# Reordered squares, Gelus, moments and subband moves in a fused splat and wavelet-convolution kernel

### What is the reference?

```python
def _L0(inp, sigma_x, sigma_y, opacity):       # splat: 48x48 patches, one Gaussian kernel per pixel of a patch
    ...
    out = jnp.einsum('bpc,phw->bchw', colors * opacity, kt)   # kt: shifted 21x21 Gaussians, p = 2304
    return clip(out, 0, 1)                     # patches put back to (B, C, H, W)

def _L1(x, dw_w, dw_b, pw_w, pw_b, cv_w, cv_b):
    t = haar_dwt(x)                            # 4 subbands: (B, 128, 48, 48)
    t = conv2d(t, dw_w, dw_b, groups=128, pad=1)   # depthwise 3x3
    t = conv2d(t, pw_w, pw_b)                  # pointwise 1x1
    t = conv2d(t, cv_w, cv_b, pad=1)           # full 3x3
    return haar_idwt(gelu(t))

x = x + _L0(_gn(x), ...)
x = x + _L1(_gn(x), ...)
```

### What does the change do?

It reorders instructions and adjusts the waits that this needs; no operation is added or dropped. On TensorE the moments of pair 0 stand after splat step 8 of tile 2 instead of step 10; the turns of tile 3's banks 2, 3 and 4 stand one step later each, and bank 2's waits for `var2`, since the moments lie in that bank. The edge product stands ahead of the convolution instead of after its first nine products. ScalarE does the squares of tile 2 ahead of the weights' conversions, the first Gelu directly after tap 0 of image 1, and two of image 1's three high parts after the last Gelu of image 0. VectorE does `gelu_bias` ahead of `depth_lo(0)`, and `image_moments(1)` two taps sooner. In the DMA queue, an odd image's right subbands wait until those of the even image have landed.

```diff
--- before.py
+++ after.py
@@ -299,9 +299,9 @@
 
 
         TURNS_AFTER = {(1, 10): [(2, 0), (2, 1), (2, 2)], (1, 14): [(2, 3)], (2, 2): [(2, 4)],
-                       (2, 5): [(3, 0), (3, 1)], (2, 9): [(3, 2)], (2, 10): [(3, 3)], (2, 11): [(3, 4)]}
+                       (2, 5): [(3, 0), (3, 1)], (2, 10): [(3, 2)], (2, 11): [(3, 3)], (2, 12): [(3, 4)]}
         TURN_WEIGHTS, FUSE_WEIGHTS = (3, 3), (3, 9)
-        MOMENTS, MOMENTS_IN = (2, 10), (0, 3)
+        MOMENTS, MOMENTS_IN = (2, 8), (0, 3)
 
         HI_AFTER = {4: [(0, 1)], 6: [(0, 2)], 8: [(0, 3)], 9: [(1, 0)], 11: [(1, 1), (1, 2)],
                     15: [(1, 3)], 16: [(1, 4)]}
@@ -446,6 +446,8 @@
                     if b >= 2:
 
                         sp.wait_ge((tpad_left, tpad_right)[t % 2], b - 1)
+                    if t % 2 and b % PB:
+                        sp.wait_ge(ht_right[b - 1], 32)
                     for n in range(2):
                         subbands_move(sp, b, t, n)
 
@@ -863,6 +865,8 @@
                                ACT.Copy).then_inc(mid_done, 1)
             clip_low(3, 0)
             normalise_subbands(1)
+            squares(2, 0)
+            squares(2, 1)
             clip_low(3, 1)
             for m, taps in enumerate(W_BANKS):
                 act.wait_ge(fused_done, m + 1)
@@ -876,9 +880,7 @@
             clip_low(3, 4)
             depth_hi(0, [2])
             tap0(1)
-            squares(2, 0)
             gelu_back(0, range(1))
-            squares(2, 1)
             squares(3, 0)
             gelu_back(0, range(1, 2))
             squares(3, 1)
@@ -886,8 +888,9 @@
             act.wait_ge(mom_done, 2)
             act.activation(rmom, bank_mom[1], ACT.Copy).then_inc(mom_copied, 1)
             gelu_back(0, range(3, NG - 1))
-            depth_hi(1)
+            depth_hi(1, [0])
             gelu_back(0, range(NG - 1, NG))
+            depth_hi(1, [1, 2])
             tap0(2)
             gelu_back(1, range(NG - 1))
             depth_hi(2, range(PARTS - 1))
@@ -941,6 +944,8 @@
                     pe.wait_ge(xh_pool, 2)
                 if turned_before(at):
                     pe.wait_ge(xt_lo_done, turned_before(at))
+                if (t, m) == (3, 2):
+                    pe.wait_ge(var2, 1)
                 for s, n in enumerate(bank_chunks(m)):
                     a, j = n // NJ, n % NJ
                     last = pe.transpose(bank_tr[TR_BANK[at]][:, P * s:P * (s + 1)],
@@ -954,7 +959,7 @@
                 pe.wait_ge(negm_done, q + 1)
                 pe.wait_ge(spread_done, PB)
                 if q == 0:
-                    pe.wait_ge(xt_lo_done, 3 * TB + 3)
+                    pe.wait_ge(xt_lo_done, 3 * TB)
                 for b in range(PB):
                     last = pe.matmul(bank_mom[q][:, MOM * b:MOM * (b + 1)], spread[:, P * b:P * (b + 1)],
                                      mom[:, MOM * q:MOM * (q + 1)], start=True, stop=True, skip_group_check=True)
@@ -1109,8 +1114,6 @@
                         pe.wait_ge(mom_copied, 1)
                     o = bank_out[n % 2][:, 0:(r1 - r0) * PATCH].rearrange("p (r c) -> p r c", c=PATCH)
                     for ws, us in ((0, 0), (1, 0), (0, 1)):
-                        if n == 0 and ws:
-                            edge_sums()
                         if us and (b, g) == MOMENTS_IN:
                             pe.wait_ge(gelu_done, n)
                             moments(1)
@@ -1127,7 +1130,7 @@
                                              stop=(t == TAP_ORDER[-1] and us == 1), skip_group_check=True)
                     last.then_inc(cv_done, 1)
 
-            pe.wait_ge(w_hi_done, len(W_BANKS))
+            edge_sums()
             pe.wait_ge(relu_done, TILES * NG - 2)
             for b in range(B):
                 convolve(b)
@@ -1327,8 +1330,6 @@
                 for g in range(PARTS + 1):
                     if g < PARTS:
                         last_tap(b, g)
-                    if (b, g) == (1, 0):
-                        image_moments(1)
                     if g:
                         depth_lo(b, g - 1)
 
@@ -1442,10 +1443,10 @@
             sums(1, 1)
             pixels_lo(2, [4])
             pixels_lo(3, [0])
+            pixels_lo(3, [1])
             full_scales()
-            pixels_lo(3, [1, 2])
             image_moments(0)
-            pixels_lo(3, [3])
+            pixels_lo(3, [2, 3])
             residual(2, 0)
             pixels_lo(3, [4])
             full_weights()
@@ -1456,12 +1457,14 @@
             last_tap(0, 1)
             weights_lo()
             last_tap(0, 2)
+            gelu_bias()
             for g in range(PARTS):
                 depth_lo(0, g)
-            gelu_bias()
             residual(3, 0)
             residual(3, 1)
-            depthwise(1)
+            depthwise(1, 1, TAPS - 2)
+            image_moments(1)
+            depthwise(1, TAPS - 2)
             finish_depth(1)
             depthwise(2)
             finish_depth(2)
```

### What does the profiler show before the change?

One profiled execution on the slowest core, in us unless ns is written; L12 is line 12 of the kernel. 1 busy time (PEld: TensorE's weight loads), 2 busy tenths in 40 slices (PEclk: granted clock), 3 DMA queues, 4 the chain that ended last, 5 costly groups with the idle time before them and its releaser, 6 DMA issues.

```text
span 224.6 us, 3449 instructions
## 1 busy us (share of the span) xinstructions
PE 197.1 (88%) x1329; PEld 127.6 (57%) x1329; DVE 187.8 (84%) x240; ACT 118.7 (53%) x225; POOL 114.9 (51%) x82
## 2 busy tenths in 40 slices
PE   1005999899999999999996999999969999999991
PEld 1003788678888888877643455444534445544460
DVE  2987959994989966999999999599997999715864
ACT  2485679613778649233669853862268222732230
POOL 0498979954250054000019996619995999015000
PEclk9999999999999999999999999999999999999999
DMA  6999700000007630000000299999638694993476
GB/s 146 224 247 210 179 3 0 0 3 12 4 18 207 114 96 3 0 3 0 0 0 4 25 231 194 240 182 224 141 93 183 161 196 81 209 171 83 105 184 158
DMA packets 12036, 24.34 MB, mean 108 GB/s; under 512 B 5602, under 2 KB 6772, under 8 KB 10996
## 3 DMA queue, kind: packets, MB, share of 16 engines
q1 hardware_dynamic: 8756, 19.48, 39.4%
q10 hardware_dynamic: 3264, 4.65, 9.4%
HBM read 5.84 MB, written 4.72 MB: 47 GB/s over the span
## 4 chain that ended last, share of the span: by engine, by line
PE 47%; DVE 37%; DMA 4%; ACT 3%; POOL 2%; issue 2%; SPq 2%; DVEq 0%; ACTq 0%; POOLq 0%
PE psum L1124 23%; PE psum L978 21%; DVE psum L1299 18%; DVE acc L1299 10%; DMA x_sb<-in_x_dram 4%; PE psum L946 3%; DVE x_sb L1204 2%; DVE xt_u L1322 2%; SPq L436 1%; DVE x_sb L1365 1%; DVE small L1159 1%; DVE ht L1184 1%; DVE xt_u L1193 1%; ACT kt L799 1%; ACT xt_u L779 1%
## 5 line engine op out<-in xcount | busy, mean ns | idle before, releaser
L1124 PE MATMUL psum<-xt_u,cv_t 128*128 128x480 f16 (+1 forms) x540 | 104.6, 356 | 3.4 <-ACT kt L799 1.7
L1124 PEld LDWEIGHTS psum<-xt_u,cv_t 128*128 128x128 f16 x540 | 52.5, 98 | 54.6 <-issue 2.8
L978 PE MATMUL psum<-kt,xt_u 128*128 128x280 f16 (+13 forms) x648 | 75.7, 276 | 1.1 <-ACT r_sb L728 0.7
L978 PEld LDWEIGHTS psum<-kt,xt_u 128*128 128x128 f16 x648 | 60.1, 99 | 15.2 <-DVE xt_u L1193 1.7
L1299 DVE SCALAR_TENSOR_TENSOR psum<-xh_t,dwc,psum 128x768 f32<-128x768 f32 (+1 forms) x36 | 64.8, 1820 | 3.3 <-ACT psum L768 2.6
L799 ACT ACTIVATE kt<-psum,small 128x10 f32<-128x10 f32 (+7 forms) x78 | 28.3, 450 | 34.3 <-PE psum L1124 34.3
L1299 DVE SCALAR_TENSOR_TENSOR acc<-xh_t,dwc,acc 128x768 f32<-128x768 f32 (+1 forms) x12 | 21.8, 1836 | 3.1 <-ACT acc L768 2.9
L728 ACT ACTIVATE r_sb<-psum,small 128x480 f32<-128x480 f32 (+1 forms) x20 | 12.1, 640 | 18.2 <-PE psum L978 18.2
L382 POOL TENSOR_TENSOR r_sb<-x_sb 128x1152 f32<-128x1152 f32 x2 | 5.3, 2642 | 30.4 <-DVE x_sb L1204 30.4
L608 POOL TENSOR_TENSOR hp<-kt 128x1152 f32<-128x1152 f32 x3 | 9.1, 3020 | 18.1 <-DMA kt<-kt 18.1
L708 ACT ACTIVATE xt_u<-psum 128x512 f16<-128x512 f32 (+1 forms) x20 | 11.0, 550 | 10.1 <-PE psum L946 9.9
(11 more groups left out here) (134 smaller groups left out, 205.7 us busy)
## 6 DMA issues: line engine op xcount, KB each, us to landing
ht<-hp SPq DMA_DIRECT2D x16, 288.0 KB, 5.2
kt<-kt ACTq DMA_DIRECT2D x12, 288.0 KB, 5.4
r_sb<-x_sb SPq DMA_DIRECT2D x12, 288.0 KB, 7.5
out_dram<-r_sb SPq DMA_DIRECT2D x12, 288.0 KB, 4.2
x_sb<-in_x_dram SPq DMA_DIRECT2D x4, 576.0 KB, 14.1
x_sb<-in_x_dram SPq DMA_DIRECT2D x4, 288.0 KB, 5.7
x_sb<-in_x_dram SPq DMA_DIRECT2D x4, 192.0 KB, 7.9
cvw<-in_L_conv_cv_w_dram SPq DMA_DIRECT2D x1, 576.0 KB, 16.6
```

The lines of the kernel that those rows point to most:

```text
L978: last = pe.matmul(o[:, lo - r0:hi - r0, c0:c1], xt[:, xs, t % 2, n, :], src[:, lo - ROWS[a][0]:hi - ROWS[a][0], :], start=(first and (xs, ...
L1124: last = pe.matmul(o[:, h0 - r0:h1 - r0, c0:c1], cv_t[:, ws, t, :], u[:, b % 2, us, h0 + dr:h1 + dr, c0 + dc:c1 + dc], start=(t == TAP_ORD ...
```

### How fast was the old version?

| what | value |
|---|---|
| median of 3 runs | 225.0 us (224.94 to 226.26) |
| profiled execution | 226.4 us, its span 224.6 us |
| TensorE busy | 197.1 us (88%) |
| VectorE busy | 187.8 us (84%) |
| ScalarE busy | 118.7 us (53%) |
| GpSimd busy | 114.9 us (51%) |
| granted TensorE clock | 0.999 |
| `full_scales` on VectorE | 74.34 to 77.46 us |
| `image_moments(0)` on VectorE | 79.56 to 80.60 us |
| moments product of pair 0 on TensorE | starts at 78.93 us |
| first product of the convolution | starts at 109.27 us |

### What did the forecast say?

TensorE was taken to set the end, its order able to give about 3.4 us; a splat about 2.5 us late was mostly won back, image 2 ready near 165.3, the end moving about 0.5 us: 224.6 us, range 223.0 to 226.6.

### Did it help?

New time over old: 1.017, so slower.

The change made the kernel slower: 1.017 times the time before (95% interval 1.012 to 1.023). Single executions took 228.2 to 233.7 us, median 231.7, against a median of 225.4 before. Four of the six, of 231.6 us and more, had a mean granted TensorE clock of 0.975 to 0.978, and the ratio takes only the shortest of these, beside the two of 228.2 us with a clock of 0.990; the profile is of one of these two, with a span of 226.4 us, and what follows explains that one.

A forecast was written before the change was run, and what follows sets the result against it.

The forecast's parts named there:

- images 0 and 1 take 52 us and 0.8 us of small products, to about 164.9: TensorE's convolution, started near 112 us instead of 109.3, was to finish images 0 and 1 at about 164.9 us.
- image 2's readiness: Image 2's depthwise result, which TensorE's convolution waits for, was to be ready near 165.3 us.
- the sooner moments: On VectorE, sooner moments were one reason given for its 2.58 us wait before image 2's taps to shrink.
- the stop of 1.75 us at the first Gelu: TensorE's convolution lost 1.75 us behind the first Gelu, which no longer stands behind two squares; this was to go.
- six such operations: VectorE's image moments ahead of var2, priced at 1.0 us, with var2 coming at about 80.4 us.
- the turn of tile 3's third bank: TensorE was to reach this turn near 78.2 us and stand 2.2 us for var2.
- the splat's end: On TensorE, the splat was to end about 2.5 us late, starting the convolution near 112 us instead of 109.3.
- the strongest way to slower: Late turn delays taps and edge product, no VectorE wait is won back: all 2.5 us reach the end, 227.5 us.
- VectorE's first taps: With the last turn late, VectorE's taps were to begin near 87.5 us instead of 86.26.
- image 2's taps: VectorE's wait of 2.58 us before these taps was to shrink, starting them near 144.4 us instead of 144.93.

### Why was the prediction wrong?

The forecast was 224.6 us, within 1% of the time before, with a range of 223.0 to 226.6; the changed kernel took 1.017 times the time before, and 228.2 us in the profiled execution.

**The main cause** is the new place of the second pair's moments on VectorE, ahead of image 1's last two depthwise taps and beside GpSimd's column sums. They took 3.35 us there instead of 1.0, image 1's first high part came at 140.15 us, and TensorE, done with image 0 at 136.88 us, stood for 3.33 us. From there 405 products ran without a gap nearly to the end. With these moments alone put back behind the first part of the last tap, the kernel took 1.001 of the time before (0.998 to 1.004). With them ahead of the last tap but behind tap 7, when GpSimd was through, it took 1.000 (0.997 to 1.003), with 1.04 us for the moments.

**The step that failed**: "images 0 and 1 take 52 us and 0.8 us of small products, to about 164.9". It let TensorE run from image 0 into image 1 without a stop. Only image 2's readiness was worked out, and the sooner moments were counted as a gain alone. They stand in VectorE's queue ahead of the taps that image 1 waits for, and before the change its part was ready at 137.71 us, with TensorE arriving at about 138.1: 0.4 us of slack, and that only thanks to the stop of 1.75 us at the first Gelu which the change removed.

**A term left out**: six such operations were priced at 1.0 us for the first pair, and took 1.03 us there (78.23 to 79.26); the second pair's had no price in the sum, and took 3.35. Two of their six operations ended with GpSimd's sums, 0.02 us after each (133.27 and 135.33 against 133.25 and 135.32 us); the reductions just ahead took 0.17 and 0.15 us while a sum ran. The Trainium skill, "SBUF — State Buffer", section "Who interferes with whom", states that a VectorE instruction with two SBUF inputs contends with a GpSimd instruction that reads SBUF, and that the one that issues first holds the shared ports to its end. The trace agrees: the 0.61 and 2.03 us are the first two operations with two tensor inputs in SBUF, and the reductions, with one, were not held.

**A cost not foreseen**: after the stop the granted clock was 0.50 for 3 us, 1.4 us of products. With the stop filled by 17 unread products the clock stayed at 1.00 there and the span fell from 226.4 to 225.0 us in the profiled execution; over four executions this kernel took 1.0125 of the time before (1.007 to 1.018), which does not set it apart from the changed kernel.

**What held**: the wait of the turn of tile 3's third bank for the first pair's variance was forecast at 2.2 us and measured 2.40; the splat's end moved by 2.1 us (110.37 against 109.43, and 1.17 us of head start that the profiled execution had ahead of all that was changed), forecast 2.5. The forecast named this delay as the strongest way to slower, at 227.5 us if all of it reached the end. That this is near the measured time is luck: with the stop of 2.4 us left in and only the second pair's moments put back the kernel took 1.001 of the time before, and with the first pair's moves undone it still took 1.012 (1.008 to 1.016). The stop at the first Gelu went, as forecast; it gave nothing, because the next stop took its place.

**Also missed**: VectorE's first taps were forecast near 87.5 us instead of 86.26 and began at 85.73, or 86.90 with the 1.17 us of head start added back; image 2's taps were forecast to begin at 144.4 us instead of 144.93 and began at 145.16; with the second pair's moments put back they began at 143.75.

**Open**: four of six executions of the changed kernel took 231.6 us and more at a lower mean clock, and where it was lowered was not recorded. Each of the four kernels with one part altered stayed under 229.4 us, in 28 executions, so these runs do not tell which part makes the longer ones.

### What carries over to other kernels?

A small operation moved forward in a full queue can delay all that stands behind it: ask first which result behind it is waited for, and how much slack that has. Price it beside what will run on the other engines at its new time, since an operation of 0.16 us took 2.03 us beside GpSimd. Before a stop on TensorE is counted as won, check that the data of the next stage would be there that much sooner.

### What did the runs show that was not expected?

Two operations on 128x2 elements lasted 0.61 and 2.03 us where they take 0.16 us alone, while the large operations around them went on unchanged: the depthwise taps on 128x2304 elements, one of whose tensor inputs is in PSUM, took 2.63 us per tap beside GpSimd's sums in both kernels. The stop of 3.33 us was followed by 3 us at a granted clock of 0.50, and one of 3.78 us at the same place, with the first pair's moves undone, by 0.50 as well, while the stops of 2.40 us for the turn and 1.70 us for image 2 were followed by 1.00 in the profiles.
